# Attention front of a three-layer kernel: norm, projection, rotation, splitting and layout moved into the block of the loop

## The chip, the cores and the metric

One core of one Trainium2 chip. The metric is the device time of one launch in microseconds (us). The median of three runs of the kernel before is 695.03 us (693.22 to 697.12).

## What is computed

Input x has 2048 tokens of 128 channels. Three layers follow one another:

```
x = x + 0.5 * ffn(layernorm(x))          # top-1 of 8 experts, 128 -> 512 -> 128, SiLU
x = x + attn(layernorm(x))               # attn(y) = y + out
x = x + 0.5 * ffn(layernorm(x))

attn(y):  xn = layernorm(y) * ln_g + ln_b
          q, k, v = xn @ Wq.T, xn @ Wk.T, xn @ Wv.T      # 8 heads of 16
          q, k = rope(q), rope(k)
          a  = softmax(causal(q @ k.T / 4)) @ v
          qp, kp = <q[..., :3], head_dirs>, <k[..., :3], head_dirs>
          g  = softmax(causal(qp[:, None] * kp[None, :])) @ v
          out = (a + head_scales * (g - a)) @ Wo.T
```

## The kernel before

The program is a row of blocks; a block ends when all its engines are done. In each block every engine has its own instruction list, written out by hand, with semaphores between them. For the attention the order is `project`, `lay_out`, `attend`, `mix_out`.

`project` (L657) works on 16 tiles of 128 tokens in four groups (`GB` = 4 tiles, 512 tokens). VectorE and ScalarE make the first layernorm into `mixed`, Pool adds it to x (L742), and a second layernorm goes into the memory of `va`. Per group: TensorE transposes four tiles (L806), ScalarE applies gain and shift on the way out of PSUM (L769, `xnT`), TensorE multiplies each tile with the 384 columns of `wqkv` in float32, tokens on the partitions (L817), and ScalarE copies Q, K and V out (L779, L780). VectorE and Pool rotate (L854, L750, L751, L861), VectorE makes the dots with `head_dirs` (L864, L866), and the rotated Q and K are split into three bf16 parts (`part0`, `part1` on ScalarE, L788 and L790; the remainders on VectorE L857 and Pool L757). TensorE transposes the parts (L832), they are copied out, stored to `parts_dram` in HBM (L733), and loaded back by `load_parts` (L654) into `qt` and `kt`, whose 99 rows are six products of parts (`PRODUCTS`) times 16 dimensions, plus three rows for a shift. Seven loads per group, 28 in all; `laid[g]` counts them.

`lay_out` (L876) turns the dots, scans the running largest key dot, splits the dots and lays them out by 48 and more transposes as `gq` and `gk` (12 rows used in each quad of 32), while SP issues the loads of groups 1 to 3.

`attend` (L1061) has 160 steps in `STEPS` (four pairs of heads, four chunks of 512 queries, the key tiles of each up to the diagonal). A step is main scores (L1142), geometric scores (L1163), two exponentials on ScalarE (L1242) and eight value matmuls (L1196). Between them `run_items` puts maxima items: scores of a tile of queries (L1179), whose maximum VectorE takes (L1276, L1279, L1282), and for each unit of eight to 32 items a closing group of five small VectorE steps (L1260 to L1265), a transpose and two small copies by SP into rows 96 to 98 of `qt`. The items of units 0 and 1 (8 and 16, `first`) and the turn of unit 0 run ahead of the first scores, in six PSUM banks (`N_BANKS`); the first scores wait for them, for `laid[0]` to `laid[3]` and for the shift of unit 0.

The tables of cosine and sine, 16 columns per tile, are part of `cf`, loaded at the start. `wqkv` and four small tensors are loaded at the start of `project`.

## Time and profile before

| | us |
|---|---|
| median of three runs | 695.03 |
| lowest, highest | 693.22, 697.12 |
| the profiled execution | 697.05 |
| its span in the profile | 695.3 |
| TensorE busy | 539.2 |
| VectorE busy | 412.0 |
| ScalarE busy | 391.6 |
| Pool busy | 131.4 |

The page has the span in 40 slices of 17.4 us; a digit is tenths of busy time, PEclk the granted TensorE clock in tenths of 2.4 GHz. A line of the order-of-time view has the start, the duration (us), engine and line, output, inputs, their shapes, and in brackets how long the engine was idle before and what released it; with x4, four instructions are merged and the duration is that of all. In a stage view each row gives a stretch, its length, busy us of each engine, the mean granted clock (1.00 is 2.4 GHz, 0.50 is 1.2 GHz), the mean busy share of the 16 DMA engines (it can pass 1 where transfers overlap) and GB/s.

### The profile page before, as it was taken

How to read it: one execution, taken by the hardware profiler on the slowest of the kernel's cores; microseconds unless marked ns; L12 is line 12 of the kernel's file. 1: busy time of each engine (PE TensorE's matmuls, PEld its weight loads, DVE VectorE, ACT ScalarE, POOL GpSimd, SP SyncE). 2: the span in 40 equal slices, each digit the busy share in tenths (PEclk: the TensorE clock that was granted, in tenths of full speed). 3: DMA queues.
4: the chain of work that ended last, by engine and by line, in shares of the span. 5: the costliest groups of instructions: out<-in, count | busy, mean ns of one | idle time of the engine just before them, and what ended most of it. 6: DMA issues, size and time to landing. Idle time of an engine off the chain costs nothing. (4 is left out here: it accounts for less than half of the span.)

```text
span 695.3 us, 10921 instructions
## 1 busy us (share of the span) xinstructions
PE 539.2 (78%) x3752; PEld 262.7 (38%) x3752; DVE 412.0 (59%) x1263; ACT 391.6 (56%) x648; POOL 131.4 (19%) x121
## 2 busy tenths in 40 slices
PE   3259921563359999999999999999999998535993
PEld 3259921242212223232332333323233222524993
DVE  4646628687774577766765666656566301664662
ACT  2136622443213466777778777787867886313662
POOL 0057742574200000000000000000000000005775
PEclk9999975775655599999999999999999999655998
DMA  8412120016970000000000000000000000021310
GB/s 290 143 38 52 44 91 10 1 46 136 231 134 1 0 1 2 1 1 2 1 1 2 2 1 1 1 3 1 1 2 1 1 1 1 0 62 36 53 50 18
DMA packets 28572, 25.43 MB, mean 37 GB/s; under 512 B 4038, under 2 KB 25967, under 8 KB 28515
## 3 DMA queue, kind: packets, MB, share of 16 engines
q1 hardware_dynamic: 25574, 19.51, 11.6%
q0 software_dynamic: 2944, 5.22, 3.4%
q8 instruction: 31, 0.51, 0.3%
q14 instruction: 23, 0.19, 0.1%
HBM read 17.21 MB, written 8.32 MB: 37 GB/s over the span
## 5 line engine op out<-in xcount | busy, mean ns | idle before, releaser
L1242 ACT ACTIVATE prob_a<-score_ps 128x1024 f32<-128x1024 f32 (+3 forms) x320 | 274.1, 895 | 113.6 <-PE score_ps L1163 72.3
L1276 DVE TENSOR_REDUCE part_max<-max_ps 128x1 f32<-128x512 f32 x186 | 125.3, 689 | 80.7 <-PE max_ps L1179 79.5
L1196 PE MATMUL acc_ps<-prob_a,va 128*32 128x512 f32 (+3 forms) x1280 | 153.8, 553 | 0.1
L1179 PE MATMUL max_ps<-kt,qt 96*128 96x512 bf16 (+3 forms) x304 | 109.9, 375 | 11.2 <-PEq L880 5.3
L466 POOL DMA_INDIRECT rows_second<-rows_dram_second,gather_index_second x23 | 22.2, 966 | 458.8 <-SPq L428 452.1
L1142 PE MATMUL score_ps<-qt,kt 99*128 99x512 bf16 (+3 forms) x320 | 88.4, 358 | 6.1 <-ACT prob_a L1242 3.1
L1163 PE MATMUL score_ps<-gq,gk 12*128 12x512 bf16 (+3 forms) x320 | 58.1, 360 | 0.2 <-ACT prob_a L1242 0.2
L1279 DVE TENSOR_REDUCE part_max<-max_ps 128x1 f32<-128x128 f32 (+2 forms) x88 | 37.1, 422 | 25.3 <-PE max_ps L1179 24.8
L1179 PEld LDWEIGHTS max_ps<-kt,qt 96*128 96x128 bf16 x304 | 28.3, 98 | 58.1 <-issue 27.9
L1163 PEld LDWEIGHTS score_ps<-gq,gk 12*128 12x128 bf16 x320 | 15.1, 91 | 82.4 <-ACT prob_a L1242 58.6
L1196 PEld LDWEIGHTS acc_ps<-prob_a,va 128*32 128x32 f32 x1280 | 25.5, 109 | 50.8 <-issue 34.4
L1142 PEld LDWEIGHTS score_ps<-qt,kt 99*128 99x128 bf16 x320 | 28.7, 100 | 25.4 <-ACT prob_a L1242 8.0
L1282 DVE CUSTOM_DVE_ANT_0 masked<-max_ps,cb 128x128 f32<-128x128 f32 x118 | 33.2, 282 | 2.5 <-PE max_ps L1179 2.4
L502 ACT ACTIVATE hT_second<-hid_ps_second,w_of_second 128x128 f32<-128x128 f32 x92 | 26.3, 369 | 14.0 <-PE hid_ps_second L527 13.2
L502 ACT ACTIVATE hT_first<-hid_ps_first,w_of_first 128x128 f32<-128x128 f32 x92 | 26.3, 369 | 13.5 <-PE hid_ps_first L527 13.3
L1296 DVE COPY acc_rows<-acc_ps 128x512 f32<-128x512 f32 x16 | 11.0, 687 | 35.0 <-PE acc_ps L1196 35.0
L466 POOL DMA_INDIRECT rows_first<-rows_dram_first,gather_index_first x23 | 22.4, 976 | 45.2 <-POOLq L233 38.5
L527 PE MATMUL hid_ps_second<-xn_col_second,w_of_second 128*128 128x128 f32 x184 | 26.4, 290 | 0.0
L527 PE MATMUL hid_ps_first<-xn_col_first,w_of_first 128*128 128x128 f32 x184 | 25.8, 285 | 0.0
L536 PE MATMUL y_ps_second<-w,hT_second 128*128 x184 | 24.9, 279 | 0.6 <-ACT hT_second L502 0.6
L536 PE MATMUL y_ps_first<-w,hT_first 128*128 x184 | 24.5, 276 | 0.8 <-ACT hT_first L502 0.6
L475 POOL DMA_INDIRECT out_x<-y_second,scatter_index_second x23 | 23.2, 1010 | 7.0 <-issue 5.8
(278 smaller groups left out, 708.1 us busy)
## 6 DMA issues: line engine op xcount, KB each, us to landing
w<-in_W SPq DMA_DIRECT2D x16, 256.0 KB, 5.9
parts_dram<-parts_turned SPq DMA_DIRECT2D x4, 768.0 KB, 7.0
kt<-parts_dram SPq DMA_DIRECT2D x8, 256.0 KB, 10.9
qt<-parts_dram SPq DMA_DIRECT2D x4, 384.0 KB, 12.0
rows_dram_first<-x_rows SPq DMA_DIRECT2D x1, 1056.0 KB, 6.0
rows_dram_second<-x_rows SPq DMA_DIRECT2D x1, 1056.0 KB, 5.7
x_rows<-in_x SPq DMA_DIRECT2D x4, 256.0 KB, 3.6
x_rows<-x_dram_first SPq DMA_DIRECT2D x4, 256.0 KB, 3.6
```

What stands on the lines that cost most here:

```text
L466: nc.gpsimd.indirect_dma_start(rows[:, b, :], None, rows_dram, at).then_inc(gathered[b % LANES], 16)
L502: last = nc.scalar.activation(hT[n][:, f, :], hid_ps[n][:, f, :], ACT.Silu, bias=w1[b % W1_AHEAD][:, F + f:F + f + 1])
L527: last = nc.tensor.matmul(hid_ps[n][:, f, :], w1[b % W1_AHEAD][:, f * P:(f + 1) * P], xnT[n][:], start=True, stop=True)
L536: last = nc.tensor.matmul(y_ps[n][:, 0:C], hT[n][:, f, :], k.w2[:, bass.ds(e * F + f * P, P)], start=(f == 0), stop=(f == KF - 1))
L1142: last = nc.tensor.matmul(score_ps[:, MAIN, hd, off:], k.kt[:, pair * 2 + hd, j * P:(j + 1) * P], k.qt[:, pair * 2 + hd, q], start=True, s ...
L1163: last = nc.tensor.matmul(score_ps[:, GEO, hd, off:], k.gk[own, h // 4, j * P:(j + 1) * P], k.gq[own, h // 4, q], start=not diagonal(st), ...
L1179: nc.tensor.matmul(m[:, 0:width], k.qt[0:KQ, h, q0:q0 + P], k.kt[0:KQ, h, w * CH:w * CH + width], start=True, stop=True).then_inc(item_rea ...
L1196: last = nc.tensor.matmul(acc_ps[c % 2][o:o + 32, off:], k.va[:, j, pair * 2 + hd, :], prob[:, st % SLOTS, kind, hd, off:], start=(st in B ...
L1242: nc.scalar.activation(prob[:, st % SLOTS, kind, :, off:], score_ps[:, kind, :, off:], ACT.Exp).then_inc(exp_done, 1)
L1276: v.tensor_reduce(row[:, DIAGONAL - c + w:DIAGONAL - c + w + 1], m[:], AX.X, ALU.max).then_inc(item_out, 1)
L1279: v.tensor_reduce(row[:, DIAGONAL + 1:DIAGONAL + 2], m[:, 0:i * P], AX.X, ALU.max)
L1282: v.tensor_tensor_reduce(masked[n % 2][:], m[:, i * P:(i + 1) * P], k.cbf("future"), 1.0, -3e38, ALU.add, ALU.max, row[:, DIAGONAL:DIAGONA ...
```

## The change

`project`, `lay_out` and `load_parts` go; their work is now in the block of `attend`, in a new order:

- The two layernorms become one: from mean and variance of x the kernel works out the scale of the second norm directly (`statistics`, first for group 0, then for the other twelve tiles), VectorE and ScalarE normalise two tiles each per group, and Pool makes x + layernorm(x) (`grow`).
- Q and K are projected transposed: the weights are stationary, `xnT` of 512 tokens moves, and the result has dimension and head on the partitions. The two halves swapped by the rotation are a second projection with permuted weights (`wqk`, made by `arrange_weights`). VectorE multiplies with cosine and sine tables [128, 2048] each, loaded at the start into `early`, the memory that later holds the probabilities; Pool adds.
- The parts are already transposed, so SP copies them from SBUF to SBUF, twelve copies of [128, 512] bf16 per group, into `qt` and `kt`.
- The dots are a matmul (`dot`), the running maximum is one scan per group, and the layout of `gq` and `gk` is made by matmuls with 0/1 matrices (`select`), 15 rows in each quad.
- The maxima items of units 0 and 1 run between the groups, in two PSUM banks.

The diff, cut to its core:

```diff
-FC = Columns(ident=P, ..., tile=NT, cos=NT * D, sin=NT * D)
+FC = Columns(ident=P, ..., tile=NT, head_columns=H, ones_rows=1, cos=T, sin=T)
+BC = Columns(ident=P, before=P, ones=P, future=P, future_t=P, queries=PARTS * HALVES * P, keys=PARTS * HALVES * P)
...
         def _(pe):
+            def project(g):
+                n = g % 2
+                pe.wait_ge(normal_v, 2 * (g + 1))
+                pe.wait_ge(normal_s, 2 * (g + 1))
...
+                for i in range(GB):
+                    last = nc.tensor.transpose(turn_ps[:, i * P:(i + 1) * P], xn[n][:, i, :], k.c("ident"))
+                last.then_inc(turned, 1)
+                pe.wait_ge(xnT_ready, g + 1)
...
+                for m in range(2):
+                    for other in range(2):
...
+                        nc.tensor.matmul(score_ps[:, m, other], wqk[:, 2 * m + other, :], xnT[n], start=True, stop=True).then_inc(projected, 1)
+                for i in range(GB):
+                    last = nc.tensor.matmul(turn_ps[:, i * P:(i + 1) * P], xnT[n][:, i * P:(i + 1) * P], k.wqkv[:, 2 * C:3 * C], start=True, stop=True)
+                last.then_inc(v_done, 1)
+            def select(g):
+                pe.wait_ge(dot_part2, g + 1)
+                pe.wait_ge(v_out, min(g + 2, NG))
+                for half in range(HALVES):
+                    if half:
+                        pe.wait_ge(gq_out, HALVES * g + 1)
+                    for a in range(PARTS):
+                        last = nc.tensor.matmul(turn_ps[:], k.selection("queries", a, half), dot_parts[:, a, :], start=(a == 0), stop=(a == PARTS - 1))
+                    last.then_inc(selected, 1)
...
+            def dot(g):
+                if g:
+                    pe.wait_ge(gk_out, HALVES * g)
+                for m in range(2):
+                    pe.wait_ge(added, 2 * g + m + 1)
+                    last = nc.tensor.matmul(dot_ps[0:DOT_ROWS], dirs_of[m][:], roped[m][0:3 * H], start=(m == 0), stop=(m == 1))
+                last.then_inc(dotted, 1)
...
+            project(0)
+            dot(0)
+            project(1)
+            select(0)
+            dot(1)
+            pe.wait_ge(laid[0], LAID)
+            run_items(first[:EARLY], 0)
+            project(2)
+            select(1)
+            dot(2)
+            pe.wait_ge(laid[1], LAID)
+            run_items(first[EARLY:-1], EARLY)
+            project(3)
+            select(2)
+            dot(3)
+            run_items(first[-1:], len(first) - 1)
+            select(3)
+            for g in range(2, NG):
+                pe.wait_ge(laid[g], LAID)
+            pe.wait_ge(ones_laid, 16)
+            pe.wait_ge(gq_out, HALVES * NG)
+            pe.wait_ge(gk_out, HALVES * NG)
             main_scores(0)
...
         def _(act):
+            roots(0, slice(0, GB))
+            roots(1, slice(GB, NT))
+            normalise(0)
+            for g in range(NG + 1):
+                if g < NG:
+                    projection_out(g)
+                    first_part(g, 0)
+                if g:
+                    dot_second(g - 1)
+                if g < NG:
+                    first_part(g, 1)
+                    second_part(g, 0)
+                    second_part(g, 1)
+                    if g + 1 < NG:
+                        normalise(g + 1)
+                if g:
+                    queries_out(g - 1)
+                if g < NG:
+                    dots_in(g)
+                    dot_first(g)
...
         @block.gpsimd
+            v.memset(k.va[:, :, :, D:], 0.0).then_inc(va_cleared, 1)
...
+            for g in range(NG):
+                for m in range(2):
+                    pool.wait_ge(multiplied, 4 * g + 2 * m + 2)
+                    v.tensor_tensor(roped[m], roped[m], rest[m], ALU.add).then_inc(added, 1)
+                grow(g)
+                for m in range(2):
+                    pool.wait_ge(part1, 2 * g + m + 1)
+                    v.tensor_tensor(parts[m][g % 2][:, 2], rest[m], parts[m][g % 2][:, 1], ALU.subtract).then_inc(part2, 1)
...
         @block.sync
+            def lay(g):
+                for m, to in enumerate((k.qt, k.kt)):
+                    sp.wait_ge(part2, 2 * g + m + 1)
+                    for j, product in enumerate(PRODUCTS):
+                        sp.dma_start(to[j * D:(j + 1) * D, :, of_group(g)], parts[m][g % 2][:, product[m]]).then_inc(laid[g], 16)
...
+            lay(0)
+            lay(1)
+            lay(2)
+            store_shift(0)
+            lay(3)
+            for u in range(1, len(UNITS)):
+                store_shift(u)
...
         def _(dve):
+            arrange_weights()
             dve.sem_inc(acc_free, 2)
             s.link(v.memset(part_max[:], -3e38))
-            run_items(first, 0)
+            moments(0)
+            statistics(0, slice(0, GB))
+            normalise(0)
+            for g in range(1, NG):
+                moments(g)
+            statistics(1, slice(GB, NT))
+            for g in range(NG + 1):
+                if g < NG:
+                    rope(g)
+                    if g + 1 < NG:
+                        normalise(g + 1)
+                if g:
+                    dot_first_rest(g - 1)
+                if g < NG:
+                    first_rest(g, 0)
+                    first_rest(g, 1)
+                if g:
+                    dot_last_part(g - 1)
+                    keys_out(g - 1)
+                if g < NG:
+                    largest(g)
+                if g == 1:
+                    run_items(first[:EARLY], 0)
+                if g == 2:
+                    run_items(first[EARLY:-1], EARLY)
+                if g == 3:
+                    run_items(first[-1:], len(first) - 1)
```

`projection_out(g)` on ScalarE is `xnT` with gain and shift out of PSUM, then the copy of V. `rope(g)` is four VectorE products of 512 columns. `largest(g)` is a scan over 512 keys and one product. `keys_out` and `queries_out` copy the selected rows out of PSUM.

## Rows read from the trace of the kernel before

**Rows 1.** The page's slices: granted TensorE clock, and GB/s of the DMA engines.

```profile
PEclk9999975775655599999999999999999999655998
...
GB/s 290 143 38 52 44 91 10 1 46 136 231 134 1 0 1 2 1 1 2 1 1 2 2 1 1 1 3 1 1 2 1 1 1 1 0 62 36 53 50 18
```

**Rows 2.** Busy time by stage, whole kernel.

```profile
core 0: us, PE busy (x) PEld busy (x) DVE busy (x) ACT busy (x) POOL busy (x), PEclk, DMA share, GB/s
...
120.00:160.00 40.00, 23.27 (x108) 14.03 (x106) 30.24 (x28) 18.47 (x43) 24.64 (x19) 0.76 0.06 20
160.00:193.00 33.00, 10.93 (x101) 8.81 (x101) 21.12 (x42) 10.24 (x11) 11.32 (x5) 0.60 1.02 204
...
208.60:600.00 391.40, 373.52 (x2599) 121.19 (x2599) 226.76 (x682) 277.68 (x325) 0.00 (x0) 0.95 0.01 1
```

**Rows 3.** Order of time, start of the attention: norm, first transposes, first projection.

```profile
102.02 1.69 DVE L191 BATCH_NORM_STATS2 halves_a<-x_rows 128x6 f32<-128x128 f32 x8 [8.59 <-PEq L428]
...
116.49 1.65 ACT L212 ACTIVATE va<-mixed,stat_a 128x128 f32<-128x128 f32 x4 [0.54 <-DVE stat_a L201]
...
117.32 1.08 PE L806 MATMUL xnT_a_ps<-cf,va 128*128 128x128 f32 x4 [24.73 <-DVE va L203]
118.51 0.78 ACT L769 ACTIVATE xnT_a<-xnT_a_ps,ln_shift,gain 128x512 f32<-128x512 f32 x1 [0.37 <-PE xnT_a_ps L806]
...
119.34 5.49 PE L817 MATMUL qkv_ps<-wqkv,xnT_a 128*128 128x384 f32 x8 [0.93 <-ACT xnT_a L769]
...
121.02 0.37 ACT L779 COPY qk<-qkv_ps 128x256 f32<-128x256 f32 x1 [1.74 <-PE qkv_ps L817]
...
122.30 0.37 ACT L779 COPY qk<-qkv_ps 128x256 f32<-128x256 f32 x1 [0.74 <-PE qkv_ps L817]
```

**Rows 4.** SP's issues of line L654 (ns min/median/max), and a stage full of them.

```profile
L654 SPq DMA_DIRECT2D kt<-parts_dram x16: 590/608/1189, 165.2 to 193.3; - x16
...
180.00:204.00 24.00, 12.56 (x86) 7.31 (x86) 15.18 (x56) 7.71 (x9) 0.00 (x0) 0.64 1.11 181
```

**Rows 5.** Order of time: one product on VectorE without and with Pool beside it.

```profile
131.04 0.77 DVE L864 TENSOR_TENSOR project_memory<-project_memory,dirs 128x192 f32<-128x192 f32 x1
...
137.79 2.12 POOL L757 TENSOR_TENSOR gk<-project_memory,gk 128x1024 bf16<-128x1024 f32 x1 [3.14 <-ACT gk L790]
137.80 2.33 DVE L864 TENSOR_TENSOR project_memory<-project_memory,dirs 128x192 f32<-128x192 f32 x1
```

**Rows 6.** Order of time: durations of instructions like the added ones.

```profile
11.71 0.59 ACT L304 COPY xnT_first<-xnT_ps_first 128x512 f32<-128x512 f32 x1 [0.31 <-PE xnT_ps_first L314]
...
26.25 0.42 DVE L370 TENSOR_TENSOR_SCAN upto_first<-full_first,in_tile_first 128x128 f32<-128x128 f32 x1
...
129.78 1.23 DVE L861 TENSOR_TENSOR project_memory<-project_memory 128x1024 f32<-128x1024 f32 x1 [1.86 <-POOL project_memory L751]
...
150.25 2.60 PE L832 MATMUL turn_ps<-cb,gq 128*128 128x128 bf16 x24
```

**Rows 7.** Order of time: VectorE ahead of the loop, begin and end of the first items.

```profile
194.73 0.12 DVE L1313 MEMSET part_max<- 128x80 f32 x1 [3.45 <-PEq L880]
...
199.72 0.68 DVE L1276 TENSOR_REDUCE part_max<-score_ps 128x1 f32<-128x512 f32 x1
...
208.41 0.18 DVE L1260 TENSOR_REDUCE shift<-part_max 128x8 f32<-128x24 f32 x1
```

**Rows 8.** Stages of 2 us around changes of the clock.

```profile
124.00:126.00 2.00, 1.49 (x6) 0.84 (x4) 0.56 (x1) 1.14 (x4) 0.52 (x1) 0.71 0.00 0
136.00:138.00 2.00, 0.00 (x0) 0.00 (x0) 1.97 (x3) 1.33 (x3) 0.21 (x1) 0.50 0.00 0
...
240.00:242.00 2.00, 2.00 (x13) 0.26 (x6) 1.53 (x8) 0.34 (x1) 0.00 (x0) 0.70 0.00 0
```

**Rows 9.** Order of time, first feed-forward: store of the rows, first gather.

```profile
23.49 0.38 SPq L296 DMA_DIRECT2D rows_dram_first<-x_rows  x1
...
38.92 1.12 POOL L466 DMA_INDIRECT rows_first<-rows_dram_first,gather_index_first  x1 [38.48 <-POOLq L233]
```

More of the change, by code:

```diff
@@ L1089, in attend @@
         max_ps = [ps(f"max_ps{n}", [P, CH]) for n in range(2)]
[L1092 to L1093 removed]
+        prob = [k.early[:, n].rearrange("p (kind hd t) -> p kind hd t", kind=2, hd=2) for n in range(SLOTS)]
+        cos, sin = k.early[:, 0], k.early[:, 1]
+        xnT = [k.early[:, 2, n * CH:(n + 1) * CH] for n in range(2)]
+        xn = [k.early[:, 2, (2 + n) * CH:(3 + n) * CH].rearrange("p (i c) -> p i c", c=C) for n in range(2)]
@@ new lines, in dot_first_rest, with dot_last_part, keys_out @@
+            def dot_first_rest(g):
+                dve.wait_ge(dot_part0, g + 1)
+                v.tensor_tensor(dots[:], dots[:], dot_parts[:, 0], ALU.subtract).then_inc(dot_rest1, 1)
+            def dot_last_part(g):
+                dve.wait_ge(dot_part1, g + 1)
+                v.tensor_tensor(dot_parts[:, 2], dots[:], dot_parts[:, 1], ALU.subtract).then_inc(dot_part2, 1)
+            def keys_out(g):
+                for half in range(HALVES):
+                    dve.wait_ge(selected, 2 * HALVES * g + 2 * half + 2)
+                    v.tensor_scalar(k.gk[:, half, of_group(g)], dot_ps[:], k.c("ones_rows"), None, ALU.add).then_inc(gk_out, 1)
```

592 lines of the change are left out of this document (213 added, 379 removed).

## The prediction

> **What bounds the kernel now.** I read the page's slices first, then busy time by stage, then the attention front in order of time. The loop of `attend` begins at 208.6 us, and of the 391.4 us from there to 600 (output projection included) TensorE is busy for 373.5 [rows 2]; no instruction of it is made cheaper by this change, so its time is kept. The front lies before it: 101.9 us, where the block after the first experts begins, to 208.6 us. There no engine is full: 120 to 160 us has TensorE at 23.3, VectorE at 30.2 and ScalarE at 18.5 of 40 us, and 160 to 193 us is the only stretch in which the DMA share is full (1.02) [rows 2]. So three things follow one another now: two layernorms (to 118.5), a chain of projecting and splitting (to about 164), and copies from `parts_dram` (to 204), beside which `lay_out` and then 24 maxima items are done. The last of them ends at 208.4 [rows 7]. The question is when the last wait ahead of `main_scores(0)` falls in the changed kernel.
>
> **Start.** The second layernorm's passes over the data go (16 statistics, 16 aggregates, 16 normalisations). Added ahead of the first statistics are 17 instructions of `arrange_weights`: six of 64 or 128 columns at about 0.25 us, eleven small ones at 0.2 (small one: 0.17 and a gap) [rows 7], 3.7 us, plus 1 us for Pool's memset of `va`, which can hold VectorE (below); bounds 0 and 2.3. Then four tiles' statistics 1.3 (0.21 each and a small aggregate [rows 3]), nine small steps and one visit to ScalarE 2.3, two normalisations 0.55. ScalarE issues `roots(1)` ahead of `normalise(0)`, so tiles 2 and 3 of group 0 wait for the other twelve tiles: 3.9 of moments, 0.9, 0.3, and two ScalarE normalisations at 0.41 [rows 3]. With the transposes (1.2, 117.32 to 118.51) the first `xnT` starts at 118.0; now it is 118.5 [rows 3]. The fused norm gains only 0.5 us.
>
> **The chain of one group.** Every engine's order is written out. TensorE: `project(g)`, `select(g-1)`, `dot(g)`, items, `project(g+1)`. ScalarE queues `xnT(g+1)` behind `dot_first(g)`. So one group's steps are not hidden by another's; I add them from one `xnT` to the next.
> - `xnT` to first matmul 0.83 (118.51 to 119.34) [rows 3].
> - Projection: four 512-column and four 128-column matmuls in float32, 2560 columns in place of 1536. Now 384 columns take 1.28 us at the low clock (0.50, 1.2 GHz): results follow at 121.02 and 122.30 [rows 3], 3.33 ns a column. That is 8.5 us low, 4.3 high (2.4 GHz). The clock, 0.50 before, stood at 0.71 over 124 to 126 [rows 8], so it rose some 5 us into such work; I take 4.8 low and the rest high, 6.7.
> - ScalarE and VectorE: 0.4 from the end of a matmul to its reader (119.34 + 1.28 to 121.02) [rows 3]; V copy, first part of Q, second part of the dots, first part of K at 0.6 each (512 columns 0.59 [rows 6]); `first_rest` and `dot_last_part` at 0.62 (1024 columns 1.23 [rows 6]); 4.2 with gaps. `dot_last_part` starts just after Pool's `part2` for Q. Now a VectorE product of 0.77 us takes 2.33 when it starts with a Pool subtraction of 2.12 [rows 5]: it is held for the whole of it. Half as many columns hold it 1.1. Sum 5.3; bounds 4.2 and 6.4.
> - `select`: four groups of three bf16 matmuls. 24 transposes of 128 columns take 2.60 [rows 6], so 512 columns are 0.43 low. Four times 1.28, the reader's 0.4 and `keys_out` 0.68 (512 columns out of PSUM [rows 7]) make 6.2; high, where the copies between halves bind, 4.1. `dot`: 2 x 512 float32 columns, 3.4 low or 1.7 high. TensorE has then idled some 4 us; now it stood at 0.50 over 136 to 138, after the idle time ahead of the third group [rows 8] (low), and `select` is 5 us of nearly unbroken work (high for `dot`): 7.9; bounds 5.8 and 9.6.
> - `dots_in` 0.95, a scan of 512 and a product, `dot_first` 0.65. Scan: 128 columns cost 0.42 [rows 6], of which some 0.16 is the fixed part that the smallest instructions show [rows 7]; four times the rest makes 1.2 for 512. Sum 3.5.
>
> Together 24.2 us. Group 0 has no dots of an earlier group: 15.0. Group 1 has the first eight items ahead of `project(2)`; their VectorE work with the five closing steps took 194.7 to 199.7 before [rows 7], the reductions themselves some 4, and with two banks in place of six and the transposes behind them I add 4.6: 28.8. Group 2 has seventeen (8.7 us before, 199.7 to 208.4 [rows 7]), I add 10.0: 34.2. Group 3: 24.2, then `dot_first_rest`, `dot_second`, `dot_last_part` 2.0 and `select(3)` 6.2, since `main_scores(0)` waits for `gk_out`: 32.4. Loop start: 118.0 + 15.0 + 28.8 + 34.2 + 32.4 = 228.4, against 208.6: 19.8 later. Bounds: all at the high clock 12.6 + 24.3 + 29.7 + 25.8, start at 210.4; all low 16.8, 32.4, 37.8, 36.0, start at 241.0.
>
> **The copies.** The stores, 6 MB of reloads and 28 queued copies give way to 48 copies SBUF to SBUF of 128 KB each, twelve per group. Issue is 0.6 us each [rows 4], 7.2 a group; at 181 GB/s [rows 4] 1.57 MB take 8.7. Group 3's begin after `part2` at about 208.5 and land by 219.5, 9 us ahead of 228.4: hidden, as long as twelve copies take under some 18 us. SP has `store_shift(0)` ahead of `lay(3)`; its item is out in group 2, so nothing is held. The Trainium skill, SBUF — State Buffer, section "Door 1: The DMA port swizzle", says that the partitions touched decide how many ports a transfer reaches, and that sixteen reach four of sixteen, at about 104 GB/s; each copy here writes sixteen partitions. By that rule a group's copies would take 15 us and land at about 225.5, still ahead, so the sum stands; with the high clock throughout they would be as late as the chain.
>
> **Edits that cost nothing.** 2.4 MB more is loaded at the start (tables of `early`, the projection weights, selections). At 290 GB/s, the page's first slice [rows 1], that is 8 us of the queue; `rows_dram_first` was issued at 23.5 and landed in about 6, while the first gather went at 38.9 [rows 9]. Estimated landing 36; cover 3 us, price if it is gone 0 to 3. Pool's adds, `grow` and `part2` (some 6 us a group) fit in 24. Block boundaries are in the absolute times. The key rows of the geometric scores grow from 12 to 15, not their columns.
>
> **How this stands to the runs.** The profiled execution took 697.05 us with a span of 695.3; the median is 695.03. I add the shift to the median: 695.0 + 19.8 = 714.8.
>
> **Rivals.**
> 1. The clock stays low in the front. For it: TensorE at 0.50 most of 160 to 208 us [rows 1, 2]. Against: the rise at 125 us in such work [rows 8]. 695.0 + 32.4 = 727.4.
> 2. The forecast's front, but the loop is entered at the high clock. Now it is entered low and stays so until 241 us, where the window 240 to 242 shows 0.70 [rows 8], though TensorE is busy nearly all the time. `select(3)` runs right up to the loop. Those 32 us would shrink by at most 16; ScalarE's exponentials and the handoffs don't shrink, so 12: 702.8.
> 3. High clock through the front, since TensorE's work there nearly doubles, but the loop as now: 695.0 + 1.8 = 696.8.
> 4. The other side: both. One mechanism, TensorE's denser work keeps the clock from group 1 into the loop; 696.8 - 12 = 684.8. It decides if `select(1)` already runs at 2.4 GHz and the first scores follow at it. Against: four idle us ahead of each `select`, in which the clock fell before.
> 5. The change doesn't do what it says: the copies and not the chain release the loop. From 18 us per group on each further us is one us; at 25 us 722.
>
> **How the numbers follow.** Forecast 0.45, rival 1 0.13, rival 2 0.12, rival 3 0.10, rival 4 0.17, rival 5 0.03. The forecast's own range, from port waits, items and start, is 707 to 722. Leaving out rival 4 and a little at the top gives 695 to 729. About 0.5% (3.5 us) is what a measurement of this kernel can tell from no change. Faster is rival 4, 0.17; within is rival 3, 0.10; slower the rest, 0.73.
>
> **What would show it.** In the changed profile: first `xnT` near 118; `xnT` to `xnT` distances of 15, 29 and 34 us, with ScalarE's `dot_first` or the items as the last thing before each; `select` after 4 us of idle TensorE at 0.5; main scores near 228 released by `gk_out`, with the last copy landed before; the clock rising some 30 us into the loop; loop, output and second experts of the old length. Wrong if the distances come out near 18 to 24 (the clock, or overlap that I deny), if `main_scores(0)` is released by a DMA, or if the loop starts at the high clock and is over 5 us shorter.

## The result, and the profile after

| | kernel before | kernel after |
|---|---|---|
| median | 696.08 us, 4 runs (693.22 to 698.82) | 718.08 us, 4 runs (715.94 to 718.62) |
| profiled execution | 697.05 us, span 695.3 | 715.94 us, span 714.2 |
| mean granted clock | 0.877 | 0.873 |

The ratio is 1.0311, 95% interval 1.0267 to 1.0355: about 22 us slower, against 19.8 forecast. These are the runs of both kernels side by side; the 695.0 that the forecast started from is the earlier median. Here and below, ratios and intervals leave out executions more than 1.5% above the fastest of the same kernel, while medians are of all.

The page of after, its clock and its GB/s in 40 slices, against [rows 1]:

```profile
PEclk9999965856565799999999999999999699755998
...
GB/s 283 276 42 55 37 82 0 72 104 2 89 11 78 0 2 1 2 2 1 1 1 2 2 1 2 1 2 2 1 1 1 2 1 1 0 61 31 51 50 20
```

The two slices at 231 and 134 GB/s (the copies of before) are gone. In their place are lower heaps at slices 8 and 9, 11 and 13 (counted from 1): the copies of groups 0 and 1, of group 2 and of group 3. The lone 6 near the end of the loop is new. Busy time by stage, against [rows 2]:

```profile
core 0: us, PE busy (x) PEld busy (x) DVE busy (x) ACT busy (x) POOL busy (x), PEclk, DMA share, GB/s
118.00:160.00 42.00, 27.49 (x63) 10.41 (x63) 20.93 (x39) 12.04 (x22) 19.75 (x16) 0.66 0.60 73
160.00:198.00 38.00, 25.79 (x59) 9.18 (x58) 22.07 (x59) 7.31 (x14) 10.04 (x8) 0.59 0.37 45
198.00:230.00 32.00, 20.47 (x45) 7.14 (x45) 13.02 (x22) 9.76 (x16) 9.29 (x8) 0.61 0.41 50
230.00:600.00 370.00, 358.48 (x2520) 112.16 (x2520) 217.31 (x651) 272.16 (x318) 0.00 (x0) 0.97 0.01 1
```

No stage ahead of the loop has a full engine: 64 to 68% of TensorE, and the DMA share, 1.02 in one stage of before, is 0.60 at most. What is long is the chain. Its beads in order of time (the last bracket is the idle time before and its releaser):

```profile
116.95 0.78 ACT L977 ACTIVATE early<-acc_ps,ln_shift,gain 128x512 f32<-128x512 f32 x1 [1.27 <-PE acc_ps L804]
133.10 0.77 ACT L977 ACTIVATE early<-acc_ps,ln_shift,gain 128x512 f32<-128x512 f32 x1
133.93 5.29 PE L813 MATMUL score_ps<-early,wqk 128*128 128x512 f32 x8 [3.87 <-ACT early L977]
139.06 1.05 PE L815 MATMUL acc_ps<-wqkv,early 128*128 128x128 f32 x8
139.87 1.55 DVE L1144 TENSOR_SCALAR early<-x_rows,mean_var,scaled 128x128 f32<-128x128 f32 x2
143.84 0.68 DVE L1167 TENSOR_TENSOR dot_parts<-dots,dot_parts 80x512 bf16<-80x512 f32 x1
144.58 1.46 PE L826 MATMUL acc_ps<-dot_parts,cb 80*128 80x512 bf16 x3 [4.47 <-DVE dot_parts L1167]
150.72 3.70 PE L840 MATMUL acc_ps<-mixed,dirs_of 24*80 24x512 f32 x4 [0.84 <-DVE gk L1172]
154.46 0.58 ACT L994 COPY dots<-acc_ps 80x512 f32<-80x512 f32 x1 [5.24 <-PE acc_ps L840]
157.10 0.62 ACT L998 CAST dot_parts<-dots 80x512 bf16<-80x512 f32 x1 [2.06 <-DVE dots L1181]
161.84 0.78 ACT L977 ACTIVATE early<-acc_ps,ln_shift,gain 128x512 f32<-128x512 f32 x1 [4.12 <-PE acc_ps L804]
198.00 0.78 ACT L977 ACTIVATE early<-acc_ps,ln_shift,gain 128x512 f32<-128x512 f32 x1 [10.93 <-PE acc_ps L804]
230.04 1.01 PE L853 MATMUL score_ps<-qt,kt 99*128 99x512 bf16 x2 [1.04 <-DVE gk L1172]
```

| | forecast | profile of after |
|---|---|---|
| first `xnT` | 118.0 | 116.95 |
| `xnT` to `xnT`, groups 0, 1, 2 | 15.0, 28.8, 34.2 | 16.15, 28.74, 36.16 |
| last `xnT` to `main_scores(0)` | 32.4 | 32.04 |
| loop start (before: 208.64) | 228.4 | 230.04 |

The loop starts 21.4 us later, and VectorE's last `gk` releases it, not a transfer. The waits of TensorE from 117 to 230 us, grouped (total us, times, longest), name the step:

```profile
PE acc_ps L826 <- DVE dot_parts L1167: 17.8, 4, 5.2
PE score_ps L813 <- ACT early L977: 6.5, 4, 3.9
```

SP's issues of the last group, then 2-us stages around the end of its transfers (columns as in the table by stage; the last two numbers are DMA share and GB/s):

```profile
211.90 3.86 SPq L1070 DMA_DIRECT2D qt<-parts  x6
215.80 4.76 SPq L1070 DMA_DIRECT2D kt<-parts  x6
```

```profile
222.00:224.00 2.00, 0.30 (x1) 0.13 (x2) 0.96 (x2) 0.62 (x1) 0.00 (x0) 0.50 1.13 121
224.00:226.00 2.00, 2.00 (x6) 0.73 (x5) 0.00 (x0) 0.59 (x1) 0.00 (x0) 0.50 0.68 74
226.00:228.00 2.00, 2.00 (x7) 0.62 (x5) 0.75 (x1) 0.24 (x1) 0.00 (x0) 0.50 0.01 2
```

The copies are over at about 225 us, 5 us ahead of the loop.

Inside the loop the two kernels do the same work, so the copies of `acc_ps` into `acc_rows` that end a unit can be laid side by side. Unit 0's comes 17.04 us later than before, those of units 1 to 13 come 13.2 later, those of 14 and 15 18.8 later. So of 21.4 us, 8.2 are given back by the end of unit 1, and 5.6 are lost again in unit 14. The granted clock (third number from the end) says how:

```profile
238.00:240.00 2.00, 2.00 (x14) 0.34 (x6) 0.22 (x1) 0.06 (x1) 0.00 (x0) 0.61 0.00 0
240.00:242.00 2.00, 1.62 (x16) 0.58 (x14) 1.85 (x6) 0.92 (x2) 0.00 (x0) 1.00 0.00 0
560.00:562.00 2.00, 1.50 (x8) 0.34 (x10) 0.00 (x0) 1.73 (x3) 0.00 (x0) 0.61 0.01 3
572.00:574.00 2.00, 2.00 (x10) 0.15 (x5) 0.18 (x1) 1.01 (x1) 0.00 (x0) 0.50 0.00 0
```

The higher clock comes at nearly the same time of day as before (about 239.5 against 241 us, [rows 8]), which is 10 us into the loop and no longer 32. It falls at 561 us, behind idle times of TensorE of 0.67 and 0.50 us, and is back at 574; before has no such fall there. 21.4 - 8.2 + 5.6 = 18.8 us, and the two profiled executions differ by 18.9.

### The profile page after: what moved, and what is told of

It is laid out like the page before. It is cut to its first block and busy times, and to the rows that moved or that the text cites. A ratio compares the mean times of both kernels' runs of the same rounds, so it can differ in the third digit from the quotient of the medians.

```text
span 714.2 us, 10720 instructions
## 1 busy us (share of the span) xinstructions
PE 566.7 (79%) x3683; PEld 263.5 (37%) x3683; DVE 395.8 (55%) x1220; ACT 388.6 (54%) x637; POOL 132.4 (19%) x130
## 5 line engine op out<-in xcount | busy, mean ns | idle before, releaser
L1037 ACT ACTIVATE early<-score_ps 128x1024 f32<-128x1024 f32 (+3 forms) x320 | 274.8, 895 | 98.0 <-PE score_ps L874 72.5
L1201 DVE TENSOR_REDUCE part_max<-max_ps 128x1 f32<-128x512 f32 x192 | 129.3, 689 | 79.8 <-PE max_ps L890 78.6
L907 PE MATMUL acc_ps<-early,va 128*32 128x512 f32 (+3 forms) x1280 | 154.4, 555 | 0.1
L890 PE MATMUL max_ps<-kt,qt 96*128 96x512 bf16 (+2 forms) x320 | 113.2, 370 | 15.5 <-DVE part_max L1201 9.6
L874 PE MATMUL score_ps<-gq,gk 15*128 15x512 bf16 (+3 forms) x320 | 58.0, 359 | 0.2 <-ACT early L1037 0.2
L1204 DVE TENSOR_REDUCE part_max<-max_ps 128x1 f32<-128x128 f32 (+2 forms) x96 | 40.3, 420 | 23.9 <-PE max_ps L890 23.5
L874 PEld LDWEIGHTS score_ps<-gq,gk 15*128 15x128 bf16 x320 | 15.1, 91 | 83.6 <-ACT early L1037 58.6
L907 PEld LDWEIGHTS acc_ps<-early,va 128*32 128x32 f32 x1280 | 25.4, 109 | 50.3 <-issue 33.0
L1207 DVE CUSTOM_DVE_ANT_0 masked<-max_ps,cb 128x128 f32<-128x128 f32 x128 | 36.0, 282 | 2.7 <-PE max_ps L890 2.3
L813 PE MATMUL score_ps<-early,wqk 128*128 128x512 f32 x32 | 23.4, 896 | 6.5 <-ACT early L977 6.5
```

What stands on the lines that cost most here:

```text
L874: last = nc.tensor.matmul(score_ps[:, GEO, hd, off:], k.gk[own, h // 4, j * P:(j + 1) * P], k.gq[own, h // 4, q], start=not diagonal(st), ...
L890: nc.tensor.matmul(m[:, 0:width], k.qt[0:KQ, h, q0:q0 + P], k.kt[0:KQ, h, w * CH:w * CH + width], start=True, stop=True).then_inc(item_rea ...
L907: last = nc.tensor.matmul(acc_ps[c % 2][o:o + 32, off:], k.va[:, j, pair * 2 + hd, :], prob[st % SLOTS][:, kind, hd, off:], start=(st in B ...
L1037: nc.scalar.activation(prob[st % SLOTS][:, kind, :, off:], score_ps[:, kind, :, off:], ACT.Exp).then_inc(exp_done, 1)
L1201: v.tensor_reduce(row[:, DIAGONAL - c + w:DIAGONAL - c + w + 1], m[:], AX.X, ALU.max).then_inc(item_out, 1)
L1204: v.tensor_reduce(row[:, DIAGONAL + 1:DIAGONAL + 2], m[:, 0:i * P], AX.X, ALU.max)
```

## The experiments

Theory: the way to the start of the loop is a chain through TensorE, ScalarE and VectorE in their written order, run mostly at the lower clock; transfers are covered. Rivals: the copies bind; the clock alone binds; GpSimd's holds of VectorE bind. Where a line below gives "from the first `xnT`", it is `main_scores(0)` minus the first `xnT` (113.1 us in after), since the first `xnT` itself moves between 116.4 and 118.9 us from one execution to the next. This figure is of one execution, and it moves as well: two kernels below with the same code in group 1 took 21.4 and 24.4 us from `xnT` to `xnT` there, one with `dot` at the higher clock (1.94 us), the other at the lower (3.58). Each run was compared with runs of the kernel before on its own chip (their medians 694.2 to 696.2).

| kernel | median us | ratio to before, 95% | from the first `xnT` |
|---|---|---|---|
| after | 718.1 | 1.031 (1.027 to 1.036) | 113.1 |
| each copy twice | 713.7 | 1.029 (1.024 to 1.034) | 112.6 |
| grow behind part2 | 718.8 | 1.034 (1.028 to 1.039) | 114.9 |
| items last | 718.3 | 1.032 (1.027 to 1.037) | 116.4 |
| busy before select | 711.7 | 1.024 (1.017 to 1.030) | 103.9 |
| next group early | 712.2 | 1.022 (1.018 to 1.026) | 108.0 |
| next group early, and busy | 705.0 | 1.006 (1.001 to 1.011) | 104.1 |
| dot parts early | 702.1 | 1.008 (1.004 to 1.011) | 97.3 |
| dot parts and next group early | 708.9 | 1.017 (1.012 to 1.023) | 102.1 |
| the same, busy at the end | 707.6 | 1.014 (1.008 to 1.019) | 109.1 |
| dot parts early, busy at the end | 703.5 | 1.007 (1.004 to 1.011) | 100.0 |
| the same, grow behind part2 | 697.1 | 1.003 (1.000 to 1.005) | 97.8 |
| before, busy ahead of the loop | 691.3 | 0.995 (0.990 to 0.999) | |

### Do the copies bind?

```diff
                         sp.dma_start(to[j * D:(j + 1) * D, :, of_group(g)], parts[m][g % 2][:, product[m]]).then_inc(laid[g], 16)
+                        sp.dma_start(scratch[g, m, j], parts[m][g % 2][:, product[m]]).then_inc(doubled[g], 16)
```

> Kernel after, with each of the 48 copies of parts into qt and kt followed by a second transfer of the same 128 KB from the same parts to a scratch tensor in DRAM (unused), so the DMA engines and SP's queue carry twice as much there; the buffers of parts are reused only when both are done. Theory (the copies are covered and have about 5 us to spare in the last group, 211.9 to 224.8 us against a loop start of 230.0): the issues of the last group take 24 times 0.60 = 14.4 us in place of 8.6 and the transfers at 120 GB/s about 26 us in place of 13, so the last real copy lands at 226 to 234 us: the loop's start moves by 0 to 5 us, and groups 1 and 2 by under 1 us; whole time 717 to 724. Rival 5 (the copies release the loop): every us of transfer counts: 24 copies more per pair of groups, main_scores(0) later by 10 to 20 us, 728 to 738.

Order of time in the last group, the last issue of a copy that counts, then TensorE at the loop's start:

```profile
226.33 0.55 SPq L1073 DMA_DIRECT2D kt<-parts  x1
...
229.87 1.01 PE L855 MATMUL score_ps<-qt,kt 99*128 99x512 bf16 x2 [1.04 <-DVE gk L1178]
```

The last copy to `kt` was issued 6 us later than in after and landed some 3 us behind its issue, at about 229.5. The loop started as before, released by `gk`. So the last group's transfers could come 5 us later at no price: the rival that they hold the loop falls. The median was even 4 us below after's, under the 717 to 724 expected; the front is shorter by 0.5 us at most, and the clock falls at another place in the loop (294 to 304 us in place of 561 to 574, with unit 2 slower by 4.4 us). The two ratios, 1.029 and 1.031, have intervals that overlap, so I don't count it as an effect of the edit.

### Do GpSimd's holds bind?

```diff
             for g in range(NG):
                 ...
-                grow(g)
                 for m in range(2):
                     pool.wait_ge(part1, 2 * g + m + 1)
                     v.tensor_tensor(parts[m][g % 2][:, 2], rest[m], parts[m][g % 2][:, 1], ALU.subtract).then_inc(part2, 1)
+                grow(g)
```

> Kernel after, with GpSimd's four x * grown - less of a group (3.7 to 5.3 us each while VectorE works beside them) moved from ahead of the two part2 subtractions to behind them, and one small memset with a semaphore so that VectorE waits for the last of them before scaled is written. Theory (part2 feeds the copies, which have slack, but the next rope multiplication waits for part2 too): the copies of a group start 4 to 12 us earlier, the chain to the loop moves by 0 to 3 us, main_scores(0) at 227 to 230; whole time 714 to 719. Rival (the port holds of GpSimd against VectorE set the group time): they only change place, no change or up to 3 us slower. Rival 5 (copies): main_scores(0) earlier by as much as the last copies are, 5 to 8 us, 708 to 713.

Nothing was gained: 718.8, and 1.8 us more from the first `xnT`. The last group's copies did not start earlier either, since `part2` then waited for ScalarE's `part1` (1.28 us in the last group). The rival's form of the expectation (they only change place) came out; `main_scores(0)` at 232.3 missed the theory's 227 to 230.

### Are the items in series?

```diff
-            pe.wait_ge(laid[0], LAID)
-            run_items(first[:EARLY], 0)
             project(2)
...
             select(3)
+            pe.wait_ge(laid[0], LAID)
+            run_items(first[:EARLY], 0)
...
```

> Kernel after, with the shift items of units 0 and 1 (24 score blocks and two turns) moved from between the groups to behind the last select; same work. Theory (the items are in series with the groups wherever they stand, 4.6 and 10 us less what the low clock takes): main_scores(0) within 3 us of 230.0, groups 2 and 3 shorter by 4 and 10 to 12 us and the tail longer by 14 to 20 us; whole time 715 to 722 us. Rival (the items between the groups cover waits of the chain, so that they cost little where they are): 6 to 12 us slower, 724 to 730. Rival 5 (copies): the wait for the last copies would be covered by the items, and the loop starts earlier by up to 5 us, 711 to 715.

From the first `xnT` to the loop 3.3 us more, and 718.3 in all, as expected (715 to 722); `main_scores(0)` came at 234.0, 1 us outside the 3 us allowed around 230.0. `xnT` to `xnT` became 24.5 and 25.1 us in groups 1 and 2 (28.7 and 36.2 before the edit), so the items cost 4.3 and 11.0 us there, against 4.6 and 10.0 in the forecast. Moved behind the last `select` they make that stretch 18.7 us longer. They are in series in both places.

### What does the lower clock cost in front of select?

```diff
+            def busy(n):
+                for _ in range(n):
+                    nc.tensor.matmul(max_ps[0][:], k.c("ident"), k.w2[:, 0:CH], start=True, stop=True)
...
             project(1)
+            busy(4)
             select(0)
...
             run_items(first[-1:], len(first) - 1)
+            pe.wait_ge(item_out, len(first))
+            busy(5)
             select(3)
```

> Kernel after, with four float32 matmuls of 512 columns (identity by w2, written to a max_ps bank that nothing reads then, results unused) ahead of select(0), select(1) and select(2), and five ahead of select(3). They lie where TensorE waits 4.4 us for dot_parts. Theory (the loop's start is a chain through the engines, and 9.8 us of each group's chain is select and dot at the lower clock): select and dot come down from 9.8 to 5 to 6.5 us in the groups where the clock holds, the matmuls themselves cost 0 to 2 us per group, so main_scores(0) comes at 215 to 222 us in place of 230.0 and the loop is entered at the higher clock; whole time 700 to 709 us. Rival 5 (the copies release the loop): the last copies land at 224.8 or later, so the loop cannot start before about 224 us; whole time 711 to 714. Rival that the terms are set by VectorE and ScalarE and not by the clock: no change or slower by the dummies' own 4 times 1 to 3 us, 718 to 728.

The same steps in group 1, order of time:

```profile
139.41 3.60 PE L921 MATMUL max_ps<-w,cf 128*128 128x512 f32 x8
144.05 0.82 PE L826 MATMUL acc_ps<-dot_parts,cb 80*128 80x512 bf16 x3 [1.04 <-DVE dot_parts L1179]
...
148.03 1.94 PE L840 MATMUL acc_ps<-mixed,dirs_of 24*80 24x512 f32 x4 [0.84 <-DVE gk L1184]
```

TensorE is at work through the gap, the clock stays at 1.00 over 138 to 150 us, and `select` and `dot` take 5.9 us (144.05 to 149.97) in place of 9.8 (144.58 to 154.42); the next two groups have 5.9 in place of 9.5 and 9.6. The start comes 9.2 us earlier from the first `xnT`. This is the term that the forecast sized wrong, taken by itself: 3.6 to 3.9 us per group between the two levels. Not every bit of it arrives:

```profile
209.79 7.11 PE L921 MATMUL max_ps<-w,cf 128*128 128x512 f32 x10 [2.79 <-DVE shiftT L1228]
```

Ahead of `select(3)` TensorE waits 5.2 us in after, but the five matmuls wait for `item_out` first and begin 2.8 us into that wait. They took 7.1 us, the first part at the lower clock, where 2.4 were free. `main_scores(0)` at 220.9 is within the 215 to 222 expected and was released by `gk`, the first scores ran at the higher clock, and the whole time, 711.7, is above the 700 to 709 expected; its four runs lie at 706 to 708 and at 715.

### Is it TensorE's order?

The next group's transposes, `xnT` and projections are put ahead of the items and of `select`:

```diff
-            project(2)
-            select(1)
-            dot(2)
+            turn_in(3)
+            select(1)
+            dot(2)
+            multiply(3)
```

`multiply(2)` stands ahead of the first items in the same way, and ScalarE and VectorE do `normalise` of the next group earlier.

> Kernel after, same work, order changed: the transposes and xnT of the next group stand ahead of select of this one, its projections right behind dot(g) and ahead of the items, and its normalise calls earlier on VectorE and ScalarE. Theory (a serial chain of written order): normalise to projection, about 4 us per group, leaves the chain in three groups and part of the projection overlaps the items; main_scores(0) at 212 to 220 us in place of 230.0, whole time 700 to 710 us at the clock as it stands. Rival 5 (copies): the copies of each group follow parts2 and move forward with it, but stay 8.7 us per group; they would hold the start only if it falls to within 3 us of their landing. Rival (the chain is set by the low clock alone, work conserved on TensorE): TensorE has 74 us of work in 112 us, order alone would give under 5 us, 713 to 718.

Only 5.1 us came from the first `xnT`, where the theory wanted 10 to 18, and 712.2 is outside its 700 to 710. Its own profile says why, in group 1's select:

```profile
163.00 2.47 DVE L1171 TENSOR_TENSOR mixed<-score_ps,early 128x512 f32<-128x512 f32 x4
...
168.62 0.68 DVE L1183 TENSOR_TENSOR dot_parts<-dots,dot_parts 80x512 bf16<-80x512 f32 x1
...
169.36 1.46 PE L832 MATMUL acc_ps<-dot_parts,cb 80*128 80x512 bf16 x3 [5.11 <-DVE dot_parts L1183]
```

TensorE had the projections ready, and waited as long as before for `dot_parts`. VectorE multiplies the next group's rotation (L1171) ahead of the two steps that finish this group's dots. The theory in its first form, that TensorE's written order is the long part, falls; the chain runs through VectorE's. Both edits in one kernel:

> Both edits before it in one kernel (next group's transposes, xnT and projections early, and the unused float32 matmuls ahead of each select). Theory: the two gains add in part: main_scores(0) at 203 to 213 us and the loop entered at the higher clock, whole time 685 to 700 us, so about as fast as the kernel before (696.1) or faster. Rival 5 (copies bind): 181 GB/s or the 120 GB/s seen in the profile of after give 8.7 to 13 us per group, 35 to 52 us from 151 us on, so no earlier than 203 and, at the slower rate, not before 215: then 700 or more. Rival (clock does nothing): as the kernel with the order alone, or 3 to 8 us slower than it.

The median of ten runs is 705.0, from 695.2 to 709.3, 7 us less than either alone. The ratio, 1.006, puts it at about 700, the upper end of what was expected. The profiled execution is the slowest of the ten (709.3). In it `main_scores(0)` came at 221.9 against 203 to 213 expected, and 104.1 us behind the first `xnT`, as with the unused matmuls alone (103.9): in that execution the two gains did not add in the front. The runs lie too far apart to draw anything finer from them.

### VectorE's and ScalarE's order: the cause

```diff
                 if g < NG:
                     rope(g)
                     ...
-                if g:
-                    dot_first_rest(g - 1)
...
-                if g:
-                    dot_last_part(g - 1)
-                    keys_out(g - 1)
+                if g:
+                    keys_out(g - 1)
...
                     run_items(first[-1:], len(first) - 1)
+                if g < NG:
+                    dot_first_rest(g)
+                    dot_last_part(g)
```

ScalarE's order changes too: `dot_second(g - 1)` stands right behind the next `xnT`, the first `queries_out` copy ahead of the second parts, and `normalise` behind the second copy. Same work, same TensorE order as in after.

> Kernel after, same work; on VectorE dot_first_rest and dot_last_part of a group come behind that group's items, ahead of the next rope, in place of behind it; on ScalarE dot_second right behind the next xnT, and the two copies of queries_out stand between first_part and normalise. Theory (VectorE's written order holds select(g) until the next group's rope is done; moving only TensorE's part, as the run with the next group early did, leaves that and gave 4.5 us of the 10 to 18 expected): the 4.4 to 5.2 us that TensorE waits for dot_parts go in groups 0, 1 and 2 (not in 3, where nothing lies between), and TensorE runs on from the projections into select, partly at the higher clock; main_scores(0) at 212 to 220 us in place of 230.0, whole time 700 to 710. Rival (ScalarE and VectorE are short of room beside the projections, so the parts only change place): 714 to 720. Rival that the copies bind, weakened by the run with each copy twice: they come 2 to 5 us earlier at most in the last group, so not before 222, 710 to 714.

TensorE at each first select, VectorE's last `gk`, and TensorE at the loop, order of time:

```profile
141.37 0.81 PE L826 MATMUL acc_ps<-dot_parts,cb 80*128 80x512 bf16 x3 [0.77 <-ACT va L982]
...
164.00 0.81 PE L826 MATMUL acc_ps<-dot_parts,cb 80*128 80x512 bf16 x3 [0.77 <-ACT va L982]
...
194.97 0.81 PE L826 MATMUL acc_ps<-dot_parts,cb 80*128 80x512 bf16 x3 [0.77 <-ACT va L982]
...
208.38 1.46 PE L826 MATMUL acc_ps<-dot_parts,cb 80*128 80x512 bf16 x3 [5.23 <-DVE dot_parts L1171]
...
213.72 0.75 DVE L1176 TENSOR_SCALAR gk<-acc_ps,cf 128x512 bf16<-128x512 f32 x1 [1.81 <-PE acc_ps L831]
...
214.97 1.01 PE L853 MATMUL score_ps<-qt,kt 99*128 99x512 bf16 x2 [1.28 <-DMA qt<-shiftT]
```

The wait of 3.6 to 4.5 us is 0.8 in three groups and unchanged in the fourth, where nothing lies between. And because TensorE goes from the projections into `select` almost without a break, `select` runs at the higher clock (0.81 in place of 1.46 for three matmuls): one reordering takes both. From the first `xnT` to the loop 97.3 us, 15.8 less than in after (21.4, 31.2 and 28.7 us from group 1 on, in place of 28.7, 36.2 and 32.0); 702.1 us, 16.0 less. `main_scores(0)` and the whole time are within what was expected. `select` at the higher clock with a wait of 0.8 came again in all three groups of two kernels below. So three quarters of what the change costs is in where a few small instructions stand: two of VectorE, and the ScalarE ones that go with them. How the gain divides between the two engines no run separates. Now, for the first time, a DMA releases the loop, though by little: `gk` was done at 214.47 and the scores began 0.50 us later, where after has 0.25. The profile names the shift of unit 1, which SP issued right behind the last copies; what the code waits for there are the copies (`laid[3]`).

Both orders together:

> The order of the kernel before it on VectorE, and of the run with the next group early on TensorE: dot_first_rest right behind largest, dot_second right behind dot_first, dot_last_part behind the items, next group's transposes, xnT and projections ahead of the items; same work as after. Theory: both changes of order together take what each alone leaves waiting: main_scores(0) at 207 to 215 us, whole time 693 to 704, about that of the kernel before. Rival (the clock): without a wait shorter than now TensorE stays at the lower clock and its 74 us of busy time in the stage become the bound: 214 to 220, 702 to 710. Rival (copies): the last group's copies run 192 to 205 us and do not bind.

708.9, worse than the order of the dots alone; the theory missed (693 to 704), and the result lies in the range of the rival on the clock (702 to 710). The transposes of the next group and the selections share the bank `acc_ps[0]`, so `select(1)` now waits for the next `xnT` on ScalarE, which stands behind two casts that wait for GpSimd:

```profile
166.69 0.62 ACT L999 CAST parts<-mixed 128x512 bf16<-128x512 f32 x1 [0.60 <-POOL mixed L1074]
167.21 0.77 ACT L987 ACTIVATE early<-acc_ps,ln_shift,gain 128x512 f32<-128x512 f32 x1
...
168.13 1.44 PE L832 MATMUL acc_ps<-dot_parts,cb 80*128 80x512 bf16 x3 [4.07 <-ACT early L987]
```

One wait has taken the other's place (4.07 for 4.46), and the clock is the lower one again: 1.44 to 1.48 us for three matmuls.

### The clock at the loop's entry

Three or more of the unused matmuls, once in each of four kernels; in the kernel before they go right ahead of `main_scores(0)`:

```diff
+            for _ in range(3):
+                nc.tensor.matmul(acc_ps[0][:], k.c("ident"), k.w2[:, 0:CH], start=True, stop=True)
             pe.wait_ge(item_out, N_FIRST)
             main_scores(0)
```

> Kernel before, with three unused float32 matmuls of 512 columns into acc_ps 0 right ahead of the loop, where TensorE waits. Theory (before enters the loop at the lower clock and stays there for 32 us, to 241 us; after rises 10.5 us into its loop, which gave back 8.3 us of the 21.4 by which its loop starts later): if the three keep TensorE at work through the wait, the higher clock comes within 10 us of the loop's start and the whole time falls by 5 to 10 us less 0 to 5 us of the matmuls' own, 686 to 696 us. Rival (the clock of the loop's first part does not depend on what TensorE did just ahead of it): 696 to 701, the higher clock at 241 us or later.

```profile
210.00:212.00 2.00, 2.00 (x6) 0.78 (x5) 0.97 (x7) 0.00 (x0) 0.00 (x0) 0.84 0.00 0
212.00:214.00 2.00, 1.47 (x14) 0.76 (x12) 0.21 (x1) 1.53 (x2) 0.00 (x0) 1.00 0.00 0
```

The clock is up as the loop begins (211.72) and still up at 250. The first unit ends 15.6 us after the start in place of 23.1, the last one 365.0 in place of 376.3. The median is 2.9 us below that of the runs beside it (691.3 against 694.2), ratio 0.995 (0.990 to 0.999): within the 686 to 696 expected, with a gain below the 5 to 10. The profiled execution (687.7) is one of the faster; the ten go from 686.1 to 697.3. It is the one kernel here that beats before, though by an interval that nearly touches 1.

In the changed kernel the place for them is ahead of `select(3)`, where TensorE waits:

> The kernel before it with six unused float32 matmuls of 512 columns ahead of select(3) alone, where TensorE waits 5 us for the dot parts and VectorE's chain: they cost 0 to 5 us there. Theory (what TensorE does just ahead of the loop decides when its clock rises, as the run of the kernel before with three such matmuls bears out: 5.7 us at the first unit's end relative to the loop's start): the loop is entered at the higher clock, main_scores(0) 0 to 3 us earlier or up to 2 later, the first unit 1.5 to 3 us shorter; whole time 690 to 700. Rival: the clock at the entry is high or rises as early without them: no change or 1 to 4 us slower than the kernel without them.

> The kernel with the dot parts finished within their own group (702.1), with three unused float32 matmuls of 512 columns ahead of select(3), where TensorE waits 5.2 us for dot_parts (3 times 1.7 us at the lower clock fills it). Theory (work without a gap ahead of the loop brings the higher clock early, as in the run of the kernel before with three such matmuls): select(3) goes from 6.6 us to 4.5 to 6, but the last copies land at 213.7 and hold the start, so main_scores(0) stays within 1 us of 215.0; the first unit ends 15.6 to 17.5 us after it in place of 20.4; whole time 696 to 700. Rival (no use: the clock in the first unit is what it is, or the matmuls push select(3) back): 701 to 708.

> The kernel just before it, with GpSimd's grow behind its part2 subtractions (as in the earlier run, where it gained nothing because part2 then waited for ScalarE's second part, and TensorE's chain was the bound). Theory (with the chain shorter the last copies hold the start; part2 of the last group starts 1 to 2 us earlier here): main_scores(0) at 213 to 214.5, 0.5 to 1.5 us faster than the kernel just before it, 695 to 699. Rival (the holds of VectorE by GpSimd only move, as the earlier run showed, 2 us later): 698 to 703.

(The 5.7 us that the first one takes from the run before it is 7.4 by the figures above, 23.1 against 15.6.) In the first, the six matmuls begin 4.0 us into the wait of 5.2, since they too wait for `item_out`, and take 8.2 us, mostly at the lower clock. They push `select(3)` back: 7.0 us more to the loop, and 707.6 against 708.9, within what these runs can tell apart and far from the 690 to 700 expected. The second did raise the clock, but look at the stages behind it (granted clock third from the end):

```profile
212.00:214.00 2.00, 1.97 (x9) 0.54 (x8) 0.75 (x1) 0.97 (x2) 0.00 (x0) 1.00 1.14 123
214.00:216.00 2.00, 0.40 (x2) 0.00 (x0) 0.75 (x1) 1.69 (x3) 0.00 (x0) 1.00 0.43 42
216.00:218.00 2.00, 1.36 (x8) 0.54 (x8) 0.00 (x0) 0.88 (x1) 0.00 (x0) 0.78 0.00 0
218.00:220.00 2.00, 1.79 (x9) 0.90 (x9) 0.29 (x1) 1.79 (x3) 0.00 (x0) 0.50 0.00 0
```

`main_scores(0)` waited 1.99 us for a transfer, and behind that gap the clock fell; it was back at 231 only, and the first unit took 19.9 us where 15.6 to 17.5 were expected. By the median there is no gain: 703.5. But four of its twelve runs took 694 to 697.4, which no run of the kernel without the matmuls reached (700.2 at best), and the profile shows one of the slower. The third moves `grow` as well: `gk` and no longer a DMA released the loop, with 1.04 us of wait, 2.1 us earlier from the first `xnT`. The clock fell here too, at about 218.5, but was back at 225. 697.1 us, ratio 1.003 (1.000 to 1.005), by its median the fastest form of the change and no slower than before by more than 0.5%. Its `main_scores(0)` (216.7) missed the expected 213 to 214.5, since that execution's first `xnT` was 2.5 us later. The same move of `grow` gained nothing in after itself, where VectorE's order was in front of it. How much of the difference between the last two (6.4 us by the medians, 3.2 by the ratios, whose intervals overlap) is `grow` and how much the clock, these runs don't separate. Matmuls put between `select(3)` and `main_scores(0)`, where the kernel before had them, were not tried in the changed kernel.

## Why the prediction was right, and where it was off

- **The mechanism** (a chain across the engines, lengthened by denser TensorE work that nothing hides) held, and so did the sum: 230.04 against 228.4. Its steps err in both directions.
- **Start**: 118.0 forecast, 116.95 measured. The memset of `va` held VectorE as feared (the first `arrange_weights` product took 1.85 us, a like one later 0.25), but weights and hold together took 4.0 us against 4.7, and the small steps ahead of the first normalisation 1.7 against 2.3. 1 us too much.
- **Group 0**: 16.15 us against 15.0; its projection took 7.4 against 6.7.
- **select and dot**, forecast 7.9, measured 9.8 (144.58 to 154.42), 9.5 and 9.6 in groups 1 to 3. `select` was sized right, 6.1 against 6.2 at the lower clock. The mis-sized term is `dot`, 3.7 against 1.7: I took it high, because 5 us of nearly unbroken matmuls stood ahead of it, and the clock was 0.50 over the whole of both. With TensorE kept busy ahead of `select` both take 5.9.
- **ScalarE and VectorE up to `select`**, forecast 5.3 with a port hold of 1.1 for `dot_last_part`; measured 4.5, and `dot_last_part` took 0.68 with no hold. It ran beside Pool's `grow`, and there it was Pool that took longer: 5.27 us for four tiles, against 3.12 where VectorE stood idle (group 1 of the last kernel with `grow` behind `part2`). A hold of VectorE sat elsewhere: `normalise` took 1.55 for two tiles where 0.60 had done in group 0, beside Pool's second add (140.03 to 141.33).
- **Projection**: 6.2 us from 133.93 to 140.11 against 6.7: the clock rose at about 137.2, 3.2 us into it, where I had taken 4.8. `dots_in` to `dot_first` 3.3 against 3.5. Items 4.3 and 11.0 against 4.6 and 10.0.
- **The waits** were named but not questioned. The forecast put "ScalarE and VectorE" between projection and `select` as a price of the change; the runs show that 16 us of the 22 is this price with the clock that follows from it, and goes with the order of a few instructions.
- **The copies**: 12 of 128 KB took 13 us (211.9 to 225), against 8.7 by the rate of [rows 4] and the end at 219.5 forecast. A stage full of them moves 121 GB/s, the writes reaching sixteen partitions each. The rule of the Trainium skill, SBUF — State Buffer, section "Door 1: The DMA port swizzle", gave 225.5, and the measured end is 225. That agreement is luck in part: the copies began at 211.9 and not at 208.5, and the measured 121 GB/s is above that rule's 104, so they took 13 us and not 15. Hidden either way, as forecast.
- **The loop** was said to be of the old length. It was 2.6 us shorter in the profiled pair: 8.2 gained where rival 2 looked for it (12 was its estimate, its condition, a high clock at the entry, did not hold; the clock came 10 us in), and 5.6 lost by a fall at 561 us that I had no row for. The forecast had looked for the clock's rise some 30 us into the loop. Why it came at 10, in a loop that was entered at the lower clock as before, the runs don't show. That two errors cancel here is luck.
- **The early loads** held nothing up: the first gather went at 38.94 us against 38.92 [rows 9].
- Rivals 3 and 4 needed TensorE's front at the higher clock. The kernel with the busy matmuls gives a part of what they rest on: with `select` and `dot` at the higher clock, and the projections still begun at the lower, 9.2 us of the 18.0 (19.8 - 1.8) that rival 3 supposed.

## What to carry to other kernels

When a step is fused into a chain across engines, ask of each engine's written order which instruction the *other* engines wait for, and put the short ones that finish a value ahead of the long ones that start the next; here two of 0.7 us on VectorE, with the ScalarE steps that go with them, were worth 16 us. A gap in TensorE can be paid twice, once as idle time and again as the lower clock of what follows, so price work behind such a gap at the lower level unless a row shows otherwise. Move an order only after looking at which buffers the moved step shares: with a bank that two steps share, a gain of 16 us became one of 9.

## What the hardware showed that I had not expected

- The lower clock of the loop's first part does not belong to the loop: with TensorE busy up to `main_scores(0)` the higher one was there at the first score, and a gap of 1.99 us ahead of it was followed by a fall at 217 us, one of 1.04 us (the kernel with `grow` moved too) by a fall at 218.5. In before the lower clock lasted 32 us into the loop although TensorE was at work for 30.4 of the first 32.6 us; in after 10, in the kernel with the reordered dots 15.
- Two falls of the clock inside the loop cost 4.4 and 5.6 us; the second came behind idle times of 0.67 and 0.50 us. Such falls come in unit 2 in some kernels (294 to 304 us with the copies doubled) and in unit 14 in others (561 to 574 in after), and differ between kernels with the same loop. This is part of what sets how finely two of them can be compared.
- Copies between SBUF tensors that write sixteen partitions each moved 118 to 127 GB/s at a DMA share of 1.13. With as many transfers to DRAM in between the same queue moved this (columns as above; last number GB/s):

```profile
212.00:226.00 14.00, 7.92 (x15) 2.09 (x14) 4.29 (x6) 2.99 (x5) 0.68 (x1) 0.50 0.73 186
```

so neither the reads nor the issue on SP, at 0.6 us an issue, was the limit of the 121 GB/s; the time from issue to landing of the copies that count fell from 6.8 us (copies to `kt` in the last group) to 3.2.
